# The eight-core layer kernel: W_down blocks cast to f16 within DRAM during the gate groups, and down's W operands loaded from ScalarE's queue

**Trace summary.** The page is one execution under the profiler, slowest core; times in us unless marked ns, Lnnn a source line. Parts: engine busy times, 40 slices in busy tenths (PEclk is TensorE's granted clock), DMA queues, the critical chain, the costliest instruction groups (busy, mean ns, idle before and its releaser), DMA issues.

```text
span 2867.7 us, 35645 instructions; the slowest of 8 cores (2825.4 to 2867.7 us)
## 1 busy us (share of the span) xinstructions
PE 2770.2 (97%) x12976; PEld 1259.5 (44%) x12976; DVE 1523.6 (53%) x1767; ACT 695.5 (24%) x810; POOL 109.2 (4%) x209
## 2 busy tenths in 40 slices
PE   5999999998999999999999999998999989999898
PEld 3544444443444444444444444443444434444344
DVE  3332456665665666666666666651223435434575
ACT  3343233333333333333333333310000100000000
POOL 1000000000000000000000000000000000000000
PEclk8999999999999999999999999999999999999999
DMA  9642158567787765657475646679956786678895
GB/s 205 191 152 84 56 115 187 172 177 195 190 187 194 179 201 132 198 167 187 138 199 160 199 137 194 176 238 302 290 158 218 269 289 243 221 273 262 284 339 193
DMA packets 281547, 570.29 MB, mean 199 GB/s; under 512 B 17664, under 2 KB 196128, under 8 KB 253600
## 3 DMA queue, kind: packets, MB, share of 16 engines
q1 hardware_dynamic: 223632, 358.14, 43.6%
q0 software_dynamic: 29520, 151.14, 17.4%
q10 hardware_dynamic: 28224, 58.73, 6.2%
HBM read 341.29 MB, written 205.82 MB: 191 GB/s over the span
## 4 chain that ended last, share of the span: by engine, by line
PE 84%; DMA 9%; DVE 4%; issue 2%; SPq 1%; ACT 1%; DVEq 0%; POOL 0%; ACTq 0%; POOLq 0%
PE ps L368 48%; PE ps L445 10%; PE ps L452 10%; PE ps L304 9%; PE ps L399 5%; DMA y_out<-ot 3%; DMA xt<-x_full 2%; DMA wraw<-wd 1%; DMA t_scr<-wt 1%; DMA f_scr<-FB 1%; PE ps L290 1%; SPq L1102 1%; DMA ys_scr<-xs 1%; PE ps L279 0%; DVE FB L859 0%
## 5 line engine op out<-in xcount | busy, mean ns | idle before, releaser
L368 PE MATMUL ps<-T,wop 128*128 128x512 f16 x2048 | 459.3, 383 | 21.0 <-ACT sA L544 21.0
L368 PE MATMUL ps<-X,wr 128*128 128x512 f16 x2048 | 452.7, 379 | 0.0
L368 PE MATMUL ps<-X,wop 128*128 128x512 f16 x2048 | 452.5, 379 | 0.0
L445 PE MATMUL ps<-Wb,F 128*128 128x512 f16 x1568 | 350.9, 382 | 21.6 <-DVE vB L947 17.3
L452 PE MATMUL ps<-Wb,F 128*128 128x512 f16 x1568 | 348.4, 381 | 0.0
L368 PEld LDWEIGHTS ps<-T,wop 128*128 128x128 f16 x2048 | 201.4, 99 | 269.3 <-issue 33.1
L368 PEld LDWEIGHTS ps<-X,wop 128*128 128x128 f16 x2048 | 200.4, 98 | 241.6
L368 PEld LDWEIGHTS ps<-X,wr 128*128 128x128 f16 x2048 | 200.3, 98 | 241.8 <-issue 0.7
L445 PEld LDWEIGHTS ps<-Wb,F 128*128 128x128 f16 x1568 | 153.5, 98 | 210.2 <-issue 28.2
L399 PE MATMUL ps<-wo,ysT 128*128 128x512 bf16 x1024 | 225.4, 384 | 15.2 <-DVE ot L871 15.2
L452 PEld LDWEIGHTS ps<-Wb,F 128*128 128x128 f16 x1568 | 154.1, 98 | 187.0 <-issue 3.8
(11 more groups left out here) (108 smaller groups left out, 2225.2 us busy)
## 6 DMA issues: line engine op xcount, KB each, us to landing
F<-f_scr SPq DMA_DIRECT2D x98, 1024.0 KB, 6.9
wr<-wgu POOLq DMA_DIRECT2D x64, 1024.0 KB, 7.8
f_scr<-FB SPq DMA_DIRECT2D x64, 896.0 KB, 9.0
f_scr<-SO SPq DMA_DIRECT2D x48, 896.0 KB, 11.3
t_scr<-wt SPq DMA_DIRECT2D x64, 512.0 KB, 9.2
Wb<-t_scr POOLq DMA_DIRECT2D x16, 2048.0 KB, 12.6
Wb<-wd POOLq DMA_DIRECT2D x12, 2048.0 KB, 12.0
xb<-x_full SPq DMA_DIRECT2D x18, 1024.0 KB, 7.7
```

The costliest lines, as they stand in the source:

```text
L368: inst = TE.matmul(bank(2 * pb + h), lhs[:, kt, :], rhs[:, kt, h * 512:(h + 1) * 512], start=bool(first) and kt == 0, stop=(kt == 7), skip ...
L445: inst = TE.matmul(bank(base + t), F_b[2 * p % 4][:, kt, t * P:(t + 1) * P], W[:, kt, :], start=fresh and kt == 0, stop=False, skip_group_ ...
```

**Old kernel.**

| | before |
|---|---|
| device time, median of 3 | 2870.22 us |
| profiled execution, the span of its slowest core | 2867.7 us |
| spans of the 8 cores in it | 2825.4 to 2867.7 us |
| TensorE (PE) busy | 2770.2 us, 97% |
| DVE busy | 1523.6 us, 53% |
| ScalarE (ACT) busy | 695.5 us, 24% |
| GpSimd (POOL) busy | 109.2 us, 4% |
| DMA moved | 570.29 MB, 199 GB/s on average |
| TensorE busy from 1300 to 1500 us (gate groups) | 200.00 us of 200, DMA share 0.61 |
| matmuls from 2030 to 2130 us (projection) | 466 in 100 us |
| TensorE's wait for `ot` (L871) in the projection | 15.2 us |
| TensorE's wait for `vB` (L947) in down | 17.3 us |

**Computes.**

```python
xn = layernorm(x)                                    # [4, 4096, 2048]
# attention branch
xp = xn @ W_in.T
dt = softplus(xp @ W_dt.T + b_dt)
a  = exp(dt[..., None] * -exp(log_A))
ys = scan(h = a * h + xp)                            # along time
attn = ys @ W_out.T
# feed-forward branch, int8 weights
gate = silu((xn @ w_gate) * s_gate)                  # 2048 -> 8192
up   = (xn @ w_up) * s_up
ffn  = ((gate * up) @ w_down) * s_down               # 8192 -> 2048
out  = x + attn + ffn
```

**Change tried.** The three raw blocks that down uses are cast from int8 to f16 within DRAM, into a new tensor `w_scr`, by 48 transfers of GpSimd's queue: one in each gate group from 26 on, and ten more after the last. GpSimd loads no `Wb` operand any more. ScalarE's queue does: the first four at tiles 14, 26, 38 and 50 of the projection (before: all four at once), the later ones in `act_down` behind the evictions of each product, with the same waits on TensorE's progress as before.

```diff
--- before.py
+++ after.py
@@ -115,6 +115,7 @@
     mx_scr = nc.dram_tensor("mx_scr", [P, 2], F32, kind="Internal").ap()
     ys_scr = nc.dram_tensor("ys_scr", [NQ, P, NE, QW], BF16, kind="Internal").ap()
     wo_scr = nc.dram_tensor("wo_scr", [NQ, P, NE, QW], BF16, kind="Internal").ap()
+    w_scr = nc.dram_tensor("w_scr", [3, 4, P, 16, QW], F16, kind="Internal").ap()
     f_scr = nc.dram_tensor("f_scr", [7, 7, P, 16, QW], F16, kind="Internal").ap()
     t_scr = nc.dram_tensor("t_scr", [4, 4, P, 16, QW], F16, kind="Internal").ap()
     r_scr = nc.dram_tensor("r_scr", [TR, DM], F32, kind="Internal").ap()
@@ -219,6 +220,7 @@
     s_f0, s_f1 = sem("s_f0"), sem("s_f1")
     s_so = [sem(f"s_so{i}") for i in range(2)]
     s_woc = sem("s_woc")
+    s_wdc = sem("s_wdc")
     s_wo = [sem(f"s_wo{i}") for i in range(2)]
     s_yl = [sem(f"s_yl{i}") for i in range(4)]
     s_xt = [sem(f"s_xt{i}") for i in range(NXT)]
@@ -583,6 +585,8 @@
                          in_=ot[n % 4][:, :]).then_inc(s_ot[n % 4], 16)
             if n in (16, 32):
                 act_wo(n // 16 + 1)
+            if n in (14, 26, 38, 50):
+                act_W(0, (n - 14) // 12)
 
     def act_r(o):
         row, col = out_tile(o)
@@ -594,6 +598,22 @@
         AC.wait_ge(s_o, o + 1)
         AC.dma_start(out=y_out[row:row + P, col:col + QW], in_=ot[o % NOT][:, :]
                      ).then_inc(s_oy[o % NOT], 16)
+
+    def act_W(qi, role):
+        slot = w_slots(qi)[role]
+        inner = (0, 2, 1, 3)[role]
+        if qi == 0 and role == 0:
+            AC.wait_ge(s_fo, 64)
+            AC.wait_ge(s_f0, 32 * 16)
+            AC.wait_ge(s_f1, 32 * 16)
+            AC.wait_ge(s_wts, 16 * 64)
+            AC.wait_ge(s_wdc, 16 * 48)
+        if qi:
+            AC.wait_ge(s_d, 28 * (qi - 1) + (16, 20, 24, 28)[role])
+        m = ORD_Q[qi]
+        src = w_scr[m] if m < 3 else t_scr[(3, 0, 1, 2)[m - 3]]
+        AC.dma_start(out=Wb[slot][:, :, :].rearrange("p k c -> p (k c)"),
+                     in_=src[inner].rearrange("p k c -> p (k c)")).then_inc(s_wl[slot], 16)
 
     def act_down():
         for i in range(4):
@@ -613,6 +633,8 @@
                         AC.wait_ge(s_us, 12 * qi + t + 1)
                     dst = vB if k == 2 else vA
                     AC.activation(out=dst[:, t, :], in_=bank(set_a + t), func=AF.Copy).then_inc(s_sn, 1)
+                if qi < 6 and k >= 3:
+                    act_W(qi + 1, k - 3)
                 if qi in OUT_Q and k in (1, 4, 5, 6):
                     for t in range(4):
                         o = outs_before(qi, k, t)
@@ -999,16 +1021,11 @@
         GP.dma_start(out=wo_scr[q, :, 4 * e:4 * e + 4, :], in_=woT[q, :, 4 * e:4 * e + 4, :]
                      ).then_inc(s_woc, 16)
 
-    def pool_W(qi, role):
-        slot = w_slots(qi)[role]
-        inner = (0, 2, 1, 3)[role]
-        m = ORD_Q[qi]
-        if qi:
-            GP.wait_ge(s_d, 28 * (qi - 1) + (20, 24, 28, 28)[role] - (4, 4, 4, 0)[role])
-        src = {0: wd[0, 0], 1: wd[1, 0], 2: wd[1, 1], 3: t_scr[3], 4: t_scr[0], 5: t_scr[1],
-               6: t_scr[2]}[m]
-        GP.dma_start(out=Wb[slot][:, :, :].rearrange("p k c -> p (k c)"),
-                     in_=src[inner].rearrange("p k c -> p (k c)")).then_inc(s_wl[slot], 16)
+    def pool_wd(i):
+        x, inner, e = i // 16, i // 4 % 4, i % 4
+        GP.dma_start(out=w_scr[x, inner, :, 4 * e:4 * e + 4, :],
+                     in_=wd[(0, 1, 1)[x], (0, 0, 1)[x], inner, :, 4 * e:4 * e + 4, :]
+                     ).then_inc(s_wdc, 16)
 
     def pool_prog():
         GP.dma_start(out=wdt_s[:, :], in_=wdtT[:, :]).then_inc(s_cstg, 16)
@@ -1032,16 +1049,10 @@
                 pool_ys(SCAN_AT[g])
             if 10 <= g < 26:
                 pool_wo(g - 10)
-        GP.wait_ge(s_m, 14 * NG)
-        GP.wait_ge(s_fo, 64)
-        GP.wait_ge(s_f0, 32 * 16)
-        GP.wait_ge(s_f1, 32 * 16)
-        GP.wait_ge(s_wts, 16 * 64)
-        for role in range(4):
-            pool_W(0, role)
-        for qi in range(1, 7):
-            for role in range(4):
-                pool_W(qi, role)
+            if g >= 26:
+                pool_wd(g - 26)
+        for i in range(38, 48):
+            pool_wd(i)
 
 
 
```

**Outcome.** Run time went up by 1.2%.

The changed kernel takes 2911.1 us, median of six runs, against 2874.4 us for the kernel before on the same chips. The ratio is 1.0116, 95% interval 1.0091 to 1.0141, which is about 33 us slower; it leaves out the runs of either kernel in which the cores of one die ran markedly slower than the others. The forecast was 2854 us (2836 to 2874), faster.

What follows compares the result with a forecast made beforehand. The prediction took TensorE, busy 97% of the span, as the bound, so only its gaps could give time. It summed 2870 - 8 (first gap) - 12 (gaps in down) + 4 (casts) = 2854 us, range 2836 to 2874.

Steps and rivals of the forecast that it cites:

- 4 us on all the casts: Gate groups and start of the projection: price of 48 casts, 12 MB read and 24 MB written, ten in a closing burst.
- the two gaps meant: TensorE's gaps in down at 2340 to 2370 and 2650 to 2680 us; some 12 of 22 us expected back.
- the way to the other side: ScalarE's queue: small transfers queue behind 2 MB loads, role 3's load waits for k=5 stores; 2886 us; slower given 0.13.
- the large packets of the W loads: If queues take turns by packet, W loads in 14.6 KB packets starve neighbours such as ScalarE's queue with 1.8 KB.
- The first gap: TensorE's gap at 2010 to 2030 us, 8.8 us; spacing the first four loads 12 tiles apart removes 8 us, chance 0.8.
- What bounds the kernel: TensorE, busy 97% of the span; only its few gaps can give time, 31 us at most.

**Why the prediction was wrong.**

The kernel went from 2874.4 to 2911.1 us (medians; ratio 1.0116, 1.0091 to 1.0141) where 2854 was forecast. The main cause is that two kinds of load now come late, those that open the projection and the last W load of an outer product, and that output stores meet more reading in down. In three parts, by means over the cores:

1. **The burst of casts at the end of the gate stage, 17 us.** The prediction saw it ("ten of them go out in a burst") and put 4 us on all the casts. Twelve casts issued within 6 us, some 9 MB read and written, are under way ahead of the `ysT` loads, and the first of these lands 32 to 37 us after its issue instead of 9 to 14; TensorE waits 16 to 20 us for it on every core. With the casts alone added to the kernel before, the projection took 247.6 us instead of 230.3; with the casts spread over earlier groups in the changed kernel, two per group, the wait was gone and the projection took 227.9. This is the term that was mis-sized most. The stretch it was taken from, gate groups with one W_out cast each, says what one cast per group does, and there these casts cost next to nothing: once they begin, TensorE's gaps in the gate stage come to 0.8 us at most on a core, at a DMA share of 0.74. It says nothing of twelve at once ahead of a load that TensorE needs.

2. **The last W load of each outer product on ScalarE's queue, 11 us.** The prediction held that `y_out` stores would wait some 10 us behind one load instead of 35 us beside it, and gain 12 us. The stores did not land sooner: the median one went from 8.3 us to 14.1 on core 0 of both kernels, and DVE waited 55.9 us for them before and 55.7 after. TensorE did wait less for DVE's tiles at the two gaps meant, 9.0 us instead of 17.7, but 17.1 us more for sums of W blocks at the same places, so that outer products 2 and 5 got longer, 112.6 and 115.9 us instead of 108.0 and 110.3. This wait the prediction had named only as the way to the other side, at 4 us for each of three changes of product: the last load is issued behind four stores that ScalarE sends as DVE finishes tiles, lands 22 to 37 us later, and holds the sums of W blocks. With only that load back on GpSimd, down took 718.7 us instead of 729.4, 3.5 to 3.7 us less at each of the three changes. The mechanism was foreseen at its size and given too small a chance.

3. **Raw blocks loaded as f16 instead of int8, 8 to 15 us in down.** This the prediction left out. A cast on the way in reads 1 MB and writes 2; the f16 load reads 2 and writes 2, just when `y_out` stores, F loads and partial sums also run. Between the kernels with all of down's loads on GpSimd's queue, down took 704.7, 706.4 and 706.8 us from int8, and 715.1 and 719.8 us from f16. Nearly all of it is in outer product 6, whose raw blocks load while output is stored: it took 98.0 to 98.1 us in the three int8 kernels, 108.6 and 109.7 in the two others, and 7 us of that is a wait at its start that is 0 in all three int8 kernels. The kernel before had said so: its two gaps in down stand where f16 blocks load beside the stores, and where int8 blocks do, at the change to product 6, it has none. The prediction put these gaps down, on an if, to the large packets of the W loads; but the int8 loads move in as many and as large ones (576 for 8.39 MB), and the median store beside them landed after 16.1 us instead of 32.4. That the doubled reading is what makes the stores late fits all this, but no run varied the bytes read alone.

Then the gains. **The first gap, 8 us at a chance of 0.8.** The gap it meant did go: TensorE's wait for `ot` after the first W load is issued was 3.6 us on the mean of the cores and is 0 on every core. What failed is its size: the 6.5 us of it on the slowest core were the most of the eight, and the spread of the four loads brought the projection behind the burst from 247.6 us to 243.9, 4 us and not 8. Without the burst it brought nothing: with only the first four loads spread, the ratio was 0.9994 (0.9983 to 1.0006), and the projection took 229.1 us instead of 230.3. There another wait for `ot`, which ends before any W load is issued, rose from 3.7 us to 6.8; why is open. **What bounds the kernel** was right: TensorE's busy time is the same, and only gaps moved.

By stages, in one execution of each kernel, the projection lost 14 us (17 less the 4 of the spread loads) and down 25 (11 by the queue, 14 by the rest, most of it the f16 blocks): 38 us on the mean of the cores, near the 33 of the ratio. Another 6 us were lost in the gate stage, in gaps before the first cast, and are not explained. The sum is not exact, as the time is that of the slowest core, and cores that lose more in the gate stage lose less in down.

**What to carry to other kernels.**

Before moving background transfers, look at where their issuing engine stops being held: work at the tail of a loop goes out all at once, and what it delays is the first load of the next stage. A load issued in program order behind stores that wait for another engine inherits that engine's lateness, so the load with the least slack should not be there; and a cast on the way in, which reads half the bytes, was worth 8 to 15 us here, where the DMA engines were busy 95% or more of the time while these loads ran. Compare a place that has a gap with a like one that has none before explaining the gap, and take its size from all cores, not from the slowest alone.

**What the runs showed of the hardware.**

- Transfers of GpSimd's queue delay another queue's loads long after they were issued: on the slowest core twelve DRAM to DRAM casts issued from 1882 to 1888 us, the last of which landed at 1929, and loads issued from SyncE from 1912 us on took 37.0 us to land at the median, against 25.9 on the slowest core before. The Trainium skill ("DMA: Bandwidth & Descriptors", section "Issuing engines are not separate DMA queues") says that transfers of all issuing engines end up on the same 16 DMA engines; this agrees.
- One such cast per 21.6 us raised the DMA share from 0.61 to 0.74 with gaps of 0.8 us at most on TensorE, and 3.9 us in all on one core with the casts alone added; two per group brought gaps of up to 7 us, on four cores above all.
- Four 2 MB loads beside `y_out` stores: from f16 in DRAM the median store took 32.4 us to land, from int8 with a cast on the way in 16.1, at equal packets and equal bytes written, on the slowest core of the kernel before.
- Issuing one 2 MB load from ScalarE in down took 0.33 to 0.4 us as a rule, but 4.3, 11.2 and 7.3 us at the ends of outer products 1, 4 and 5 on the slowest core, when the stores ahead of it were still under way.
